# Store waits behind the barriers, kept constants, and identity transposes at seven stage boundaries of a two-layer transformer

## The edit

The waits for a stage's stores leave its end. The stage hands the semaphores to the next one, which waits for them where it first reads those rows through HBM or overwrites the buffers. The constants live in one allocation for the whole program and are made once, in a0. The router makes its reciprocal roots in four pieces, one for each batch. `keep_working` transposes the identity into a bank that nobody reads, at the start of a0, f, r and e, at the end of a0, f, p and a1, and once in the tail of a0 (counts 48; 40 and 38; 18; 32; 34; 18; 26; 52).

```diff
+def keep_working(pe, bank, square, times):
+    for _ in range(times):
+        pe.transpose(bank, square, square)
...
-        c = constants(st, nc)
+        c = {**kept, "ones": sb("ones", [P, P], F32)}
...
                 store(TILES - 1)
-                for i in range(3):
+                for i in range(1, 3):
                     sp.wait_ge(stored[i], 16 * NT * len(range(i, B, 3)))
...
                 pe.wait_ge(s["consts_made"], CONSTS)
+                keep_working(pe, bank[7][:, 0:P], c["ident"][:], 48)
...
+                    if G == GROUPS0 + 1:
+                        keep_working(pe, bank[0][:, 0:P], c["ident"][:], 40)
+                keep_working(pe, bank[0][:, 0:P], c["ident"][:], 38)
...
+        return stored[(B - 1) % 3], 16 * NT * len(range((B - 1) % 3, B, 3))
...
-def layer0_ffn(nc, d, x_in, x_out, h, early):
+def layer0_ffn(nc, d, x_in, x_out, h, early, rows_stored, c):
...
+                    if u == 2:
+                        sp.wait_ge(*rows_stored)
...
-                for u in range(2):
-                    sp.wait_ge(stored[u], 16 * (UNITS // 2))
...
-                make_constants(pool, c, consts_made)
...
+                    if n == EARLY0 + 3:
+                        act.wait_ge(*rows_stored)
...
-                pe.wait_ge(consts_made, CONSTS)
...
+                keep_working(pe, gu_ps[0][:, 0:P], c["ident"][:], 18)
                 turn(0)
...
+                keep_working(pe, gu_ps[0][:, 0:P], c["ident"][:], 32)
...
-def layer1_projections(nc, d, x_in, scr, early, h):
+def layer1_projections(nc, d, x_in, scr, early, h, rows_stored):
...
-                for slot in range(RING_T):
-                    sp.wait_ge(t_stored[slot], 32 * len(range(slot, ITEMS, RING_T)))
                 for u in range(2):
-                    sp.wait_ge(v_stored[u], 32 * TILES)
                     sp.wait_ge(r_stored[u], 16 * (TILES // 2))
...
-                pe.wait_ge(s["consts_made"], 3)
...
+                keep_working(pe, x_ps[:, 0:P], c["ident"][:], 34)
...
+        def wait_stored(eng, tiles):
+            for slot in range(RING_T):
+                eng.wait_ge(t_stored[slot], 32 * (tiles * TURNED // RING_T))
+            for u in range(2):
+                eng.wait_ge(v_stored[u], 32 * tiles)
...
+                wait_stored(sp, NT)
                 load_v(0, 0)
...
                 load_rows(sp, early, scr, x_src, 1)
+                wait_stored(sp, TILES)
...
-                for u in range(2):
-                    sp.wait_ge(x_stored[u], 16 * (TILES // 2))
                 sp.wait_ge(s["zero_stored"], 16 * (OUT_ROWS // P))
...
+                wait_stored(act, TILES)
                 for k in range(HEADS1 + 2):
...
+                keep_working(pe, s_ps[:, 0, 0:P], c["ident"][:], 18)
...
                 for b in ORDER:
+                    if b == B - 1:
+                        for u in range(2):
+                            sp.wait_ge(rows_stored[u], 16 * (TILES // 2))
...
-                pool.tensor_tensor(rstd[:], ve[:], mhalf16[:], ALU.pow).then_inc(s["rstd_ready"], 1)
-                make_constants(pool, c, s["consts_made"])
+                for b in ORDER:
+                    pool.tensor_tensor(rstd[:, b * NT:b * NT + NT], ve[:, b * NT:b * NT + NT], mhalf16[:, 0:NT],
+                                       ALU.pow).then_inc(s["rstd_ready"], 1)
...
-                pe.wait_ge(s["consts_made"], CONSTS)
+                keep_working(pe, slot_ps[:, 0:P], c["ident"][:], 26)
                 turn(0)
...
-                make_constants(pool, c, s["consts_made"])
...
-                pe.wait_ge(s["consts_made"], CONSTS)
...
+                keep_working(pe, y_ps[0][:, 0:P], c["ident"][:], 52)
                 turn_x(0)
```

More of the change, by code:

```diff
@@ L265, with layer0_attention @@
 PIECES_AT = GROUPS0 - 15
-def layer0_attention(nc, d, x_out, h):
+def layer0_attention(nc, d, x_out, h, kept):
     with ExitStack() as ctx:
@@ L1163, in layer0_ffn @@
         split_lo, down_lo = h["s"]["split_lo"], h["s"]["down_lo"]
-        (consts_made, gate_loaded, gated, x_ready, normed, x_turned, x_hi,
+        (gate_loaded, gated, x_ready, normed, x_turned, x_hi,
          x_lo, gu_done, tanhed, h_made, h_hi, h_lo, y_done, squared, var_ready, rstd_ready, ms_ready, rms_ready,
          y_used, step_dve) = (
-             sem(n) for n in "consts_made gate_loaded gated x_ready normed "
+             sem(n) for n in "gate_loaded gated x_ready normed "
              "x_turned x_hi x_lo gu_done tanhed h_made h_hi h_lo y_done squared var_ready rstd_ready ms_ready "
@@ L1428, in layer0_ffn @@
         st.clear()
+        return stored
 H1 = 16
@@ L1450, with attention_buffers @@
 SHARED_CH = 3
-def attention_buffers(st, nc):
+def attention_buffers(st, nc, c):
     sb, sem = st.sb, st.sem
-    c = {"ident": sb("ident", [P, P], F32), "identb": sb("identb", [P, P], BF16), "mhalf": sb("mhalf", [P, 1], F32)}
     split = [sb(f"split{i}", [P, SHARED_CH * KC * 512], F32R) for i in range(2)]
@@ L1536, in layer1_projections @@
         c = early["c"]
+        vs = [sb(f"vs{i}", [P, 2, 512], F32R) for i in range(2)]
         own = [sb(f"w{i}", [P, CHUNKS - SHARED_CH, KC, 512], F32R) for i in range(2)]
@@ L1554, in layer1_projections @@
         turned = [sb(f"turned{i}", [P, RING_T, 512], F32R) for i in range(2)]
-        vs = [sb(f"vs{i}", [P, 2, 512], F32R) for i in range(2)]
         bank = [ps(f"bank{i}", [P, 512], F32) for i in range(8)]
@@ L1592, in load @@
                     u = g % 2
+                    if g == 2:
+                        for sem_of_rows in rows_stored:
+                            sp.wait_ge(sem_of_rows, 16 * (UNITS // 2))
                     if g >= 2:
@@ L1655, in _ @@
             def _(pool):
[L1656 to L1662, removed]
                 pool.memset(mhalf16[:], -0.5).then_inc(s["consts_made"], 1)
                 pool.memset(early["future"][:], 0.0).then_inc(s["consts_made"], 1)
-                pool.wait_ge(s["consts_made"], 6)
+                pool.wait_ge(s["consts_made"], 2)
                 pool.affine_select(out=early["future"][:], in_=early["future"][:], compare_op=ALU.is_ge, fill=BIG, base=0,
@@ L1763, in _ @@
                             n_v = 2 * g + (ch == V_CTX)
+                            if n_v == 0:
+                                for sem_of_rows in rows_stored:
+                                    act.wait_ge(sem_of_rows, 16 * (UNITS // 2))
                             if n_v >= 2:
@@ L1934, in layer1_projections @@
         st.clear()
+        return t_stored, v_stored
 def layer1_scratch(nc):
@@ L1947, with layer1_attention @@
 ZERO_QUAD = 12
-def layer1_attention(nc, d, x_in, scr, x_out, early, moments):
+def layer1_attention(nc, d, x_in, scr, x_out, early, moments, heads_stored):
     with ExitStack() as ctx:
@@ L1965, in layer1_attention @@
         prob = sb("prob", [P, 4, M1], F32)
-        probT = [sb(f"probT{i}", [P, 2, M1 // P, 2, P], F32R) for i in range(2)]
         oT = [sb(f"oT{i}", [P, 2, 2, P], F32R) for i in range(2)]
         mx, nb, rsum, rinv = (sb(n, [P, 4], F32) for n in ("mx", "nb", "rsum", "rinv"))
+        probT = [sb(f"probT{i}", [P, 2, M1 // P, 2, P], F32R) for i in range(2)]
         s_ps = ps("s_ps", [P, 2, M1], F32)
@@ L1981, in layer1_attention @@
         x_dst = x_out[0:T].rearrange("(g p) d -> g p d", p=P)
+        t_stored, v_stored = heads_stored
+        def wait_stored(eng, tiles):
[3 more added lines that the diff above has]
+                eng.wait_ge(v_stored[u], 32 * tiles)
         def blocks(k):
@@ L2270, in layer1_attention @@
         st.clear()
+        return x_stored
 E = 64
@@ L2284, with route @@
 HALF = T // 2
-def route(nc, d, x_in, table, out, slots, ring, load, moments):
+def route(nc, d, x_in, table, out, slots, ring, load, moments, rows_stored, c):
     with ExitStack() as ctx:
@@ L2346, in _ @@
                 prefetch(0, 2)
-                sp.wait_ge(s["consts_made"], CONSTS + 2)
+                sp.wait_ge(s["consts_made"], 1)
                 sp.dma_start(table[T:], zeros[:]).then_inc(s["zero_stored"], 16)
@@ L2362, in _ @@
                 pool.wait_ge(s["var_ready"], 1)
-                pool.tensor_tensor(rstd[:], ve[:], mhalf16[:], ALU.pow).then_inc(s["rstd_ready"], 1)
-                make_constants(pool, c, s["consts_made"])
+                for b in ORDER:
+                    pool.tensor_tensor(rstd[:, b * NT:b * NT + NT], ve[:, b * NT:b * NT + NT], mhalf16[:, 0:NT],
+                                       ALU.pow).then_inc(s["rstd_ready"], 1)
                 pool.memset(zeros[:], 0.0).then_inc(s["consts_made"], 1)
                 pool.memset(mirror[:], 0.0).then_inc(s["consts_made"], 1)
-                pool.wait_ge(s["consts_made"], CONSTS + 2)
+                pool.wait_ge(s["consts_made"], 2)
                 pool.affine_select(out=mirror[:], in_=mirror[:], compare_op=ALU.not_equal, fill=1.0, base=1 - P,
@@ L2374, in normalise @@
                     b = ORDER[j]
```

(33 more changed lines are left out.)

## The program it belongs to

```python
x = x + tanh(g_xattn[0]) * L0_xattn(layernorm(x), ctx_2048, mask, ...)   # 16 heads, 8-bit q and output projections
x = x + tanh(g_ffn[0])   * L0_ffn(layernorm(x), ...)                     # 4-bit packed weights, RMS norm of the output
x = x + tanh(g_xattn[1]) * L1_xattn(layernorm(x), ctx_2048, ...)         # 16 query heads, 4 key heads, rotary, causal + context
x = x + tanh(g_ffn[1])   * L1_ffn(layernorm(x), ...)                     # 64 experts, top 8, capacity 128
```

## Where the time went without the edit

| | |
|---|---|
| median of 3 runs | 2875.52 us (2870.35 to 2885.74) |
| the profiled execution | 2882.89 us, its span 2881.1 us, mean granted PE clock 0.957 |
| PE busy | 2610.5 us (91%), 17291 instructions |
| DVE, ACT, POOL busy | 1696.8 us (59%), 1291.3 us (45%), 859.3 us (30%) |
| transposes L2136 of a1 | x1664, 225.1 us, mean 274 ns |
| transposes L736 of a0 | x1024, 162.1 us, mean 287 ns |
| chain that ended last | DMA 6%, PE 6%, issue 1%, DVE 1% |

### Profiler output for the unedited kernel

How to read it: one execution, slowest core, us unless ns; L and a number is a source line. 1 busy time by engine, 2 the same in 40 slices (tenths; PEclk the granted TensorE clock), 3 DMA queues, 4 the chain that set the end, 5 groups by cost and what they waited for, 6 DMA issues and landing times. The chain is left out here.

```text
span 2881.1 us, 48674 instructions
## 1 busy us (share of the span) xinstructions
PE 2610.5 (91%) x17291; PEld 2102.2 (73%) x17291; DVE 1696.8 (59%) x3807; ACT 1291.3 (45%) x3417; POOL 859.3 (30%) x868
## 2 busy tenths in 40 slices
PE   6999986799998899998999999999999983698895
PEld 4666754699997688886888888888888873455552
DVE  6767787834344666665766666666666657222221
ACT  4777775322223444443655555555555541111221
POOL 3344312000001555553322222222222220344443
PEclk9999998899999999999999999999999995899997
DMA  3110022300012555557512421421231118999976
GB/s 139 42 49 20 20 71 63 101 30 16 30 38 97 177 192 191 187 179 238 159 45 89 143 63 56 142 64 49 87 116 45 38 55 279 257 285 290 296 172 113
DMA packets 227279, 340.07 MB, mean 118 GB/s; under 512 B 24800, under 2 KB 111200, under 8 KB 226528
## 3 DMA queue, kind: packets, MB, share of 16 engines
q1 hardware_dynamic: 209728, 293.56, 32.3%
q0 software_dynamic: 14912, 39.85, 6.7%
q10 hardware_dynamic: 2400, 3.55, 0.4%
HBM read 230.56 MB, written 110.53 MB: 118 GB/s over the span
## 5 line engine op out<-in xcount | busy, mean ns | idle before, releaser
L2057 POOL TENSOR_SCALAR a_prob<-a_prob,a_rinv 128x640 f32<-128x640 f32 (+3 forms) x256 | 253.3, 989 | 750.9 <-DVE a_rinv L2218 750.9
L2208 DVE TENSOR_REDUCE a_mx<-a_s_ps 128x1 f32<-128x640 f32 (+3 forms) x256 | 262.2, 1024 | 251.7 <-PE a_s_ps L2128 245.6
L2081 ACT ACTIVATE a_probT<-a_t_ps 128x512 fp32r<-128x512 f32 (+3 forms) x512 | 237.3, 516 | 349.8 <-PE a_t_ps L2136 349.7
L2224 DVE TENSOR_TENSOR a_probT<-a_t_ps,a_probT 128x512 fp32r<-128x512 f32 (+3 forms) x512 | 276.6, 582 | 44.7 <-ACT a_probT L2081 44.4
L2072 ACT ACTIVATE a_prob<-a_s_ps,a_nb,a_rs 128x640 f32<-128x640 f32 (+3 forms) x256 | 268.0, 1047 | 13.3 <-DVE a_nb L2209 13.3
L137 PE MATMUL a_o_ps<-a_probT,a_v 128*128 128x256 f32 x832 | 246.4, 296 | 0.0
L138 PE MATMUL a_o_ps<-a_probT,a_v 128*128 128x256 f32 x832 | 233.9, 281 | 0.0
L139 PE MATMUL a_o_ps<-a_probT,a_v 128*128 128x256 f32 x832 | 233.8, 281 | 0.0
L2136 PE MATMUL a_t_ps<-h_ident,a_prob 128*128 128x128 f32 x1664 | 225.1, 274 | 2.2 <-POOL a_prob L2057 2.1
L2136 PEld LDWEIGHTS a_t_ps<-h_ident,a_prob 128*128 128x128 f32 x1664 | 194.4, 141 | 25.0 <-POOL a_prob L2057 2.5
L736 PEld LDWEIGHTS a_bank<-a_ident,a_prob 128*128 128x128 f32 x1024 | 112.2, 143 | 123.0 <-ACT a_prob L580 96.4
(11 more groups left out here) (326 smaller groups left out, 7115.9 us busy)
## 6 DMA issues: line engine op xcount, KB each, us to landing
m_ring<-in_w_gate SPq DMA_DIRECT2D x64, 384.0 KB
m_ring<-in_w_up SPq DMA_DIRECT2D x64, 384.0 KB
m_ring<-in_w_down SPq DMA_DIRECT2D x64, 384.0 KB
l_q_hi<-p_turned SPq DMA_DIRECT2D x64, 256.0 KB, 2.4
l_q_lo<-p_turned SPq DMA_DIRECT2D x64, 256.0 KB, 2.1
h_split<-l_q_hi SPq DMA_DIRECT2D x62, 256.0 KB, 3.1
h_split<-l_q_lo SPq DMA_DIRECT2D x62, 256.0 KB, 3.8
l_v_hi<-p_vs SPq DMA_DIRECT2D x32, 256.0 KB, 2.3
```

The lines of the kernel that those rows point to most:

```text
L2057: pool.tensor_scalar(prob[:, k % 4, 0:w], prob[:, k % 4, 0:w], rinv[:, k % 4:k % 4 + 1], 1.0, ALU.mult, ALU.mult).then_inc(s["weighted"], 1)
L2081: act.activation(probT[0][:, pair % 2, i * 4:i * 4 + n, k % 2], t_ps[i][:, 0:n * P].rearrange("p (m n) -> p m n", n=P), ACT.Copy).then_inc ...
L2208: step(dve.tensor_reduce(mx[:, k % 4:k % 4 + 1], s_ps[:, k % 2, 0:w], AX.X, ALU.max))
L2224: dve.tensor_tensor(probT[1][:, pair % 2, i * 4:i * 4 + n, k % 2], t_ps[i][:, 0:n * P].rearrange("p (m n) -> p m n", n=P), probT[0][:, pai ...
```

## On the chip

The kernel needs nearly the same time, 0.37% less.

The changed kernel takes 2865.89 us (median of 20 runs, 2857.51 to 2869.20) against 2877.22 us for the kernel before (20 runs, 2866.62 to 2885.74). The ratio is 0.9963, with a 95% interval of 0.9953 to 0.9974: faster, by 11.3 us, where 25 us were forecast.

What follows compares the result with a forecast made beforehand. TensorE was taken to set the pace, busy 2610.5 of 2881.1 us, with the change acting at stage boundaries. Terms of 1.5, 3, 4.5, 4, 7.5 and 4.5 us gave 25 us: 2850 us forecast, between 2836 and 2864 us.

Steps and rivals of the forecast that it cites:

- fixed time at the boundaries: Stage boundaries: store landings of some 2 us at two, up to 6 us before second attention, and constants remade each time, go.
- the long stretches behind each boundary: Behind each boundary: long TensorE-bound stretches carry the gain on; the expert stage may swallow some of the last two terms.
- a term of 4: Boundary from projections to second attention: 4 us of the 25 us forecast gain.
- The terms of 3 us for the feed-forward, 4.5 us for the projections and 7.5 us for the router: Boundaries first attention to feed-forward, on to projections, and second attention to router: gains of 3, 4.5 and 7.5 us.
- the outcome within 0.5%: Whole kernel: time within 0.5% of the kernel before, chance 0.12; faster by over 0.5% had 0.85, slower 0.03.
- the clock's return: Dense half-clock stretches, about 5 us in projections and 15 in router: up to half comes back, part of it lost.
- the router (7.5 us): Boundary from second attention to router, where TensorE waits 8.9 us and then works full at clock 0.50: 7.5 us gain.
- the experts (4.5 us): Boundary from router to experts, with 43.7 us of gather waits, 12.5 us of them at the start: 4.5 us gain.
- the start (1.5 us): Start of the program: 1.5 us of the 25 us forecast gain.
- The way to the other side: All seven places: transposes outlast gaps, run at half clock, hold barriers and work back 4 us each against 20 saved: 2884 us.

## Looking back

### Why the forecast of 2850 us was wrong: the fixed time was there, the clock and the constants gave nothing that shows in the times

**The main cause.** The whole gain comes from the store waits that left the ends of the stages. With them moved, no transposes and the constants remade in each stage, the kernel takes 2864.50 us against 2875.89 us (ratio 0.9958, interval 0.9941 to 0.9974). With the transposes and the kept constants in place and the waits put back it takes 2873.73 us against 2873.47 us (0.9998). Read at the four boundaries in six profiled executions (one each of the kernel before, the changed kernel and four kernels with parts of the change left out), the moved waits take 1.1 us from the gap before the feed-forward (22.3 against 23.3 on average), 2.4 us at the projections (7.3 against 9.7), 3.9 us at the second attention (6.0 against 9.9) and 1.3 us at the router (16.8 against 18.1), 8.6 us together. The two kernels that differ only in the waits, with kept constants and no transposes, differ by 9.8 us (2864.03 against 2873.83), the kernel with the waits moved and the constants remade and the kernel before by 11.4 us (2864.50 against 2875.89). The 1 to 3 us above 8.6 are not placed, and are within the uncertainty of these times. TensorE's waits at the four boundaries tell the same: 35.6 us in sum before and 35.3 us with kept constants alone, 26.3 and 26.6 us in the two kernels with moved waits and no transposes.

The wait at the end of the feed-forward is seen in the timeline, before and then after (last addition on DVE, store issued, first instruction of the projections):

```profile
915.49 0.75 DVE L1389 SCALAR_TENSOR_TENSOR hx_rows<-f_bank,f_rg,hx_rows 128x512 f32<-128x512 f32 x1
916.43 0.37 SPq L1211 DMA_DIRECT2D x<-hx_rows  x1
920.10 0.20 POOL L1656 MEMSET h_ident<- 128x128 f32 x1 [4.84 <-POOLq L105]
```

```profile
919.88 0.75 DVE L1398 SCALAR_TENSOR_TENSOR hx_rows<-f_bank,f_rg,hx_rows 128x512 f32<-128x512 f32 x1
920.81 0.37 SPq L1222 DMA_DIRECT2D x<-hx_rows  x1
922.26 0.37 SPq L1633 DMA_DIRECT2D p_cosw<-in_cos  x1
```

From the store's issue to the next stage it was 3.7 us and is 1.5 us. The Trainium skill, in DMA: Bandwidth & Descriptors, section "Anatomy of one DMA — SWDGE (gpsimd) path", says that most of a transfer's fixed time of about 2 us is the confirmation of its last byte. These stores are issued by SP, another path than that section's, and the trace agrees in size: the 512 KB store shown lands 2.8 us after its issue and the 256 KB store at the end of the second attention 2.0 us after its own. How much of it is the confirmation no run here shows.

**Right: fixed time at the boundaries, carried on by the stretches behind.** The forecast added up 25 us of gain from store landings (some 2 us at two boundaries, up to 6 us before the second attention), remade constants and the clock, and held that the long stretches behind each boundary carry the gain on. They did: the gaps give 8.6 us, the whole kernel 9.8 to 11.4 us. The 3.9 us measured at the second attention stand beside a term of 4. The terms of 3 us for the feed-forward, 4.5 us for the projections and 7.5 us for the router held 1.1, 2.4 and 1.3 us of store waits. What the forecast booked beyond the store waits, some 16 of the 25 us, was for the clock and the remade constants; it does not split a term between the two. The measured ratio of 0.9963 is the outcome within 0.5% that the forecast gave a chance of 0.12.

**Wrong: the clock's return ("of which up to half comes back").** The forecast counted some 20 us of dense work at half clock behind the gaps and took up to half of it as gain. Two kernels that differ only in the transposes, with the waits at the stages' ends, have mean granted clocks of 0.9664 and 0.9586 (12 runs each), that is 193 and 238 us at half clock, and medians of 2873.73 and 2873.83 us. With the waits moved, the kernel takes 2865.89 us with transposes and 2864.03 us without, each 0.4% under the kernel before. So 45 us less of half clock brought 0.1 us, uncertain by about 4 us. The Trainium skill, in TensorE: Matmul & The Clock Gate, section "Terms", prices the throttled time at itself times the share of the clock that is missing; by that the 45 us would be worth 22 us, an estimate. These runs do not agree. Counted from the clock and the matmul records of the profiled executions, most of the half clock that went was time in which TensorE stood idle: 89.1 and 91.8 us of it with transposes, 121.4 and 133.5 us without (the first of each pair with the waits moved). Real matmuls ran at half clock for 98.2 and 84.1 us with transposes and 94.6 and 112.8 us without.

The projections show how real work can get the clock back and gain little: their first matmuls run at the full clock after the change and at half before, and yet the splitting of weights on DVE, which feeds them, takes the same time. Its rows in the tile view (count: duration ns min/median/max, first and last start us), before and after:

```profile
L1497 DVE TENSOR_TENSOR p_w<-h_words,p_w x10: 1209/1226/2307, 923.6 to 954.3; 128x1024 fp32r<-128x1024 f32 x10
```

```profile
L1506 DVE TENSOR_TENSOR p_w<-h_words,p_w x10: 1211/1226/2308, 924.8 to 955.8; 128x1024 fp32r<-128x1024 f32 x10
```

That is 30.7 and 31.0 us from the first to the last. Faster matmuls wait longer for the next piece: TensorE's waits for it went from 4.3 to 5.3 us. From the first projection to the last rotated transpose the stage takes 425.4 us with the transposes, starting at the full clock, and 425.6 us without them, starting at half. The forecast had said that splitting and loads also set the pace there, and still booked most of the half. The one stage where the clock's return is seen is the second attention: 986.1 and 986.4 us from the first score to the last probability transpose with the transposes, 987.4 to 988.2 us in the three changed kernels without, so about 1 us.

**Wrong: the router (7.5 us) and the experts (4.5 us).** The forecast started from TensorE's waits of 8.9 us in the router and 12.5 us at the experts' start, and counted on the kept identity and the clock behind them without saying how much on each. The profile put the router's wait down to POOL, but the constants had been ready 0.7 us before TensorE began; the normalised row tile came last. With constants kept and nothing else changed, the same wait is 8.8 us and names ScalarE, and the kernel takes 2873.83 us against 2873.47 us. After the change the real work begins 5.73 us after the first row load's issue, against 5.12 us before: the start of the stage is paced by its loads. The router's clock gave nothing either: from its first transpose to its first key transpose it takes 30.5 and 32.0 us with the transposes, 31.1 and 29.8 us without. In the experts the gather is issued 1.8 us sooner after the lists and lands later, after 9.35 us instead of 7.84 us, with the transfer engines full beside it (a share of 1.01 to 1.07 in the windows from 2444 to 2456 us); their first transpose comes 13.7 us after the lists, against 14.0 us. In the projections the wait of 7.1 us that named the identity is 6.6 us with the constants kept. So a wait's length was not the price of the constants that it named: in the router another input came within a us of them.

**Wrong: the start (1.5 us).** The first score comes at 43.8 us after the change and at 43.7 us with the waits put back, at 43.5, 44.5 and 44.1 us in the three kernels without transposes, and at 45.0 us before. With one execution of each, no part of it can be put down to the 48 transposes.

**The way to the other side.** The feared cost of the transposes is real but small: the first attention's last group ended 0.8 us before the next stage could start, and without it that stage starts 1.4 us after the last store's issue, not 2.2 us. At the experts' start they cost 0.9 us. Together with what they give it comes to nothing that these times can measure, not to the 8 us of loss that the forecast named as its strongest other end.

### What to carry to other kernels

Before pricing a wait, look for the input that would end it if the named one came at once: here a row load stood within 1 us behind the identity. A barrier that waits for a store's landing stops every engine, so moving that wait to the first reader paid where the other parts did not; time at half clock that is regained paid little where TensorE stood idle in it or waited for another engine behind it. Leaving one part of a change out at a time, against the same kernel, showed that the 306 extra transposes and the kept constants could go without a loss that the times show.

### What the runs showed that was not expected

The clock falls again soon after the feeding. In the experts the 52 transposes raised it from 0.50 to 1.00 by 2450 us; they ended at 2452.6 (2444.28 + 8.35), and the first gathered tile came 1.9 us later. Its first transposes still ran at 1.00, and the matmuls from 2456 us on at half clock after all (windows of the changed kernel):

```profile
2446.00:2448.00 2.00, 2.00 (x12) 2.00 (x11) 0.00 (x0) 0.00 (x0) 1.47 (x2) 0.50 1.01 269
...
2450.00:2452.00 2.00, 2.00 (x21) 2.00 (x19) 0.00 (x0) 0.00 (x0) 0.40 (x1) 1.00 1.03 270
2452.00:2454.00 2.00, 0.62 (x6) 0.39 (x4) 0.00 (x0) 0.00 (x0) 0.00 (x0) 1.00 1.02 376
2454.00:2456.00 2.00, 0.83 (x5) 0.64 (x5) 0.00 (x0) 0.60 (x1) 0.00 (x0) 1.00 1.07 345
2456.00:2458.00 2.00, 2.00 (x4) 1.12 (x5) 0.00 (x0) 0.00 (x0) 0.00 (x0) 0.55 1.02 253
```

In the router it was at 0.50 from 2368 to 2374 us while TensorE was busy for all of it, after a sparse stretch before, and back at 1.00 behind that.

The record of the clock begins late: before the change the first 17 us read 1.00, yet matmuls of one shape started 0.43 us apart (11.94, 12.37, 12.79) and later 0.23 us apart (17.39, 17.62, 17.85). Nothing about the clock of that first stretch can be read from that column; it has to be read from the spacing.

Two stages took another time in the changed kernel and in all four kernels with parts of it left out. From its first up matmul to its last down matmul the feed-forward took 398.8 us before and 401.6 to 403.7 us in the five; from its first score to its last probability transpose the second attention took 992.4 us before and 986.1 to 988.2 us. The single matmuls moved with it (tile view of the feed-forward, before and after; the median is 280 ns in all five):

```profile
L137 PE MATMUL f_bank<-f_xT,f_gu x384: 276/276/420, 534.2 to 897.8; 128*128 128x256 f32 x192
```

```profile
L137 PE MATMUL f_bank<-f_xT,f_gu x384: 277/280/579, 534.5 to 902.2; 128*128 128x256 f32 x192
```

The two shifts, about 4 us more and 5 us less, nearly cancel. All five kernels share the new places of constants and buffers in memory, and no run tested whether that is the cause. The pair that differs only in the waits, with kept constants and no transposes, shares them too, so its 9.8 us stand.
